# A bias band added to attention scores: two 128-column products in a row, or two 64-column products side by side

## The chip, the cores and the metric

The kernel runs on the 8 cores of one Trainium2 chip, two dies of four cores each. Every core does the same program on its own data, without talking to the others. The metric is device microseconds of the slowest core, from one execution. Within a core five engines run their own instruction streams and meet at semaphores: TensorE (matrix products, "PE" in the profile, its weight loads "PEld"), VectorE (DVE), ScalarE (ACT), GpSimd (POOL) and SyncE (SP), which issues the DMAs.

## The reference

The input x has the shape (4, 64, 64, 1024): batch, channel, feature, time. There are two layers, each adding its result to x.

```
x = x + attention(group_norm(x))
x = x + gate(group_norm(x))

attention: xi  = w_in @ x over channels            (8 heads of 64 features)
           q,k = w_qk @ xi                         (64 features each, per head)
           sim = (q k^T + bias) / sqrt(64)         1024 x 1024 per head
           bias[n, m] = rel_bias[bucket(m - n), head]
           out = w_out @ (softmax(sim) v)
gate:      g = x * sigmoid(x @ W^T + b);  0 where |g| < threshold
```

The bucket of a distance is its own up to 7, grows with the logarithm after that, and from 128 on it is one constant for each sign. So the bias of a score is a constant left and right of the diagonal, except in a band around the diagonal, where it depends on the distance between key and query: on the diagonals of the score matrix it is the same.

## The kernel before, in words

A pair of cores shares a batch element; each of them computes the attention of all 8 heads and, of the second layer, its half of the features. A first phase (until about 70 us) loads x, mixes channels into heads and collects sums and squares for the norm. TensorE's products there are 32 columns wide: a group of four writes to PSUM partitions 0, 32, 64 and 96 (lines 538, 543 and 517), and between the groups come full-width transposes of 128 columns (line 511). All of them are in fp32.

The second phase is the attention. Numbers are held as fp16 heads with fp16 rests, so that sums come out nearly as in fp32. For each head, the function `head` of TensorE walks over eight blocks of 128 keys (j = 0 to 7), and in each block it does in this order: the projection of the next head (line 584, at j = 0 only), pieces of the next head's maxima (`m_use`, lines 613 and 616), the scores of this block (`scores`), and the products of probabilities with values of the block two earlier (`pv`, lines 676, 678, 684). The order is written out by hand in the program; nothing plans it at run time.

`scores` makes a block of 128 keys (the PSUM partitions) by 1024 queries (the columns), in two halves of 512. Each half is a product of 112 rows (line 652: K's head with Q's head, row maxima and the bias's constants), a product of 128 rows (line 653: the cross terms with the rests), and, where the half meets the band, two more products (line 657). The band of key block j covers the queries from 128 (j - 1) to 128 (j + 2), cut at the ends of the half: `band(j, half)` returns the columns, and ten of the sixteen halves of a head have some. The band's values depend on the distance alone, so they lie in DRAM as vectors (`dvec_d`, with a head part and a rest part in fp16), and SP loads them into the tile `D` so that each partition starts one element further on (`hankel`). A product with the reversed identity `rev` (128 by 128, the stationary operand) brings the rows into order and adds them to the scores; l = 0 adds the head part and l = 1 the rest. The product with D of l = 0 and 1 has the full 128 rows and 128 columns of output.

ScalarE then takes the exponential of the half (line 904) and copies the block to fp16 (line 912), VectorE or GpSimd make the rest (lines 1206 and 987), and `pv` uses both. The matmul that closes a half raises `s_rdy`.

The band's tile has two buffers, for even and odd heads. SP's function `load_head` (lines 433 to 448) loads for a head first the head part for the maxima (`DM`, line 441), then, through `between`, the row of maxima of the head before (`load_row`, line 460), and then D (line 448), once all scores of the head two before are done. Behind it in SP's queue stand the copies of Q's and K's heads for the maxima (`copy_heads`, lines 454 and 455), which wait for ScalarE. Before the first scores, SP issues `load_head(0)`, `load_head(1)` and then the loads of the second layer's weights W (line 466). TensorE waits for D at the first block of a head (`d_ld`).

The third phase (from about 340 us) is the second layer, whose large product is line 792.

Of the kernel before, what the change touches and what calls it, by code (L numbers as in the profile page):

```python
# [13 lines left out]
F16 = mybir.dt.float16  # L14
# [5 lines left out]
P = 128  # L20
NC, NF, T = 64, 64, 1024
NH = 8
# [18 lines left out]
BAND = 3 * P  # L41
# [24 lines left out]
def constants():  # L66

    p = np.arange(P)
    c = {}
    rows = (p[:, None] // NH)  # L70
    c["pack32"] = np.concatenate([
        np.eye(P),
        (p[:, None] // GROUP == p[None, :] // GROUP) / GROUP,
        np.ones((P, P)),
        p[:, None] // GROUP == np.arange(P // GROUP)[None, :],
        rows % FC == np.arange(FC)[None, :],
        rows == np.arange(P // NH)[None, :],
        (p[:, None] >= BROW) & (p[:, None] < BROW + TB),
        (p[:, None] >= BROW + TB) & (p[:, None] < KROWS),
        p[:, None] % NH < NH - 1,  # L80
        p[:, None] % GROUP == 0,
        p[:, None] % GROUP == 1,
    ], 1).astype(np.float32)
    n = np.arange(T)
    base = np.zeros((P, T), np.float16)
    krow = np.zeros((KROWS - MROW, T), np.float16)
    krow[0:TB] = 1.0
    for j in range(TB):
        for r in (j, TB + j):
            base[BROW + r] = n < P * j + P // 2  # L90
            krow[BROW - MROW + r] = n // P == j
    of_head = (p[:, None] % NH == np.arange(NH)[None, :]).astype(np.float16)
    c["pack16"] = np.concatenate([np.eye(P, dtype=np.float16)[::-1], base, of_head], 1)
    c["krow"] = krow
    mx = np.zeros((TB, TB, P), np.float16)
    mx[np.arange(TB), np.arange(TB)] = -1.0
    c["mxmask"] = mx.reshape(TB, T)
    nb = BUCKETS // 2
    rel = 255 - np.arange(4 * P)
    m = np.abs(rel)  # L100
    large = nb // 2 + (np.log(np.maximum(m, 1).astype(np.float32) / np.float32(8)) / np.float32(np.log(16.0))
                       * np.float32(8)).astype(np.int32)
    bucket = (rel >= 0) * nb + np.where(m < nb // 2, m, np.minimum(large, nb - 1))
    pick = (np.arange(BUCKETS)[:, None] == bucket[None, :]).astype(np.float32)
    left, right = pick.copy(), pick.copy()
    left[BUCKETS - 1] -= 1.0
    right[nb - 1] -= 1.0
    side = np.zeros((BUCKETS, 2, P), np.float32)
    side[BUCKETS - 1, 0] = side[nb - 1, 1] = (p >= BROW) & (p < KROWS)
    c["bucket"] = np.concatenate([left, right, side.reshape(BUCKETS, 2 * P)], 1)  # L110
    return c

def build(nc, x, x_own, weights, setup_weights, w_qk, W, C, out):
    ctx = ExitStack()
    with ctx:
        def sb(name, shape, dt):
            return ctx.enter_context(nc.sbuf_tensor(name, shape, dt))

        def sem(name):  # L120
            return ctx.enter_context(nc.semaphore(name))

        dvec_d = nc.dram_tensor("bias_vectors", (NH, 2, 2, 512), F16, kind="Internal").ap()
# [7 lines left out]
        wqkL = sb("wqkL", [P, CB, 2 * HF], F16)  # L132
        NP32 = 3 * P + 4 + FC + P // NH + 5
        pack32 = sb("pack32", [P, NP32], F32)
        pack16 = sb("pack16", [P, P + T + NH], F16)
        mxmask = sb("mxmask", [TB, TB, P], F16)
        wt = sb("small_weights", [P, WCOLS + TB + 1], F32)
        kxy = wt[:, 0:32]
# [36 lines left out]
            (0, 4), (4, 12), (12, 28), (28, 30), (30, 31), (31, 33)))  # L175
        assert FC == 8 and m0 + 33 == NP32
        rev, basemask, headcols = pack16[:, 0:P], pack16[:, P:P + T], pack16[:, P + T:P + T + NH]

        AREA = 16384
        area = sb("area", [P, AREA], F32)  # L180
# [5 lines left out]
        def view(words, dt=F32):  # L186
            a = area[:, used[0]:used[0] + words]
            used[0] += words
            assert used[0] <= AREA, used[0]
            return a.bitcast(F16) if dt == F16 else a  # L190
# [37 lines left out]
        QB = [view(T // 2, F16) for _ in range(2)]  # L228
        KB = [view(T // 2, F16) for _ in range(2)]
        V = [view(TB * VW // 2, F16).rearrange("p (k v) -> p k v", k=TB) for _ in range(2)]  # L230
        D = [view(2 * BAND // 2, F16).rearrange("p (l w) -> p l w", l=2) for _ in range(2)]
        DM = [view(BAND // 2, F16) for _ in range(2)]
        P32 = [view(T) for _ in range(2)]
        Phi = [view(T // 2, F16) for _ in range(2)]
# [19 lines left out]
        def bank(k):  # L254
            return ps[:, k, :]
# [37 lines left out]
        d_ld = [sem(f"band_loaded{s}") for s in range(2)]  # L293
# [62 lines left out]
        def wait_turn(eng, prev, cur, i):  # L356

            q = TURNS.index(i) - 3
            if TURNS[q] is None:
                q -= 3  # L360
            if q < 0 and prev is None:
                return
            eng.wait_ge(e_done, (cur if q >= 0 else prev) * 2 * TB + TURNS[q] + 1)
# [18 lines left out]
        def hankel(src):  # L382
            return bass.AP(tensor=src.tensor, offset=src.offset, ap=[[1, P], *[list(d) for d in list(src.ap)[1:]]])

        def piece(p):

            n = min(p, UNITS - 1)
            a, z = (0, CH) if p < UNITS - 1 else (CH // 2 * (p - n), CH // 2 * (p - n + 1))
            return n // TB, n % TB, a, z  # L390
# [11 lines left out]
        def _(sp):  # L402
# [31 lines left out]
            def load_head(h, between=None):  # L434
                s = h % 2
                if h >= 2:

                    sp.wait_ge(m_rdy, (h - 1) * MUSES)
                for side in range(2):
                    src = dvec_d[h:h + 1, side, 0:1, side * 192:side * 192 + 192]  # L440
                    sp.dma_start(DM[s][:, side * 192:side * 192 + 192].unsqueeze(1), hankel(src)).then_inc(dm_ld[s], 16)
                if between is not None:
                    between()
                if h >= 2:
                    sp.wait_ge(s_rdy, (h - 1) * 2 * TB)
                for side in range(2):
                    src = dvec_d[h:h + 1, side, :, side * 192:side * 192 + 192]
                    sp.dma_start(D[s][:, :, side * 192:side * 192 + 192], hankel(src)).then_inc(d_ld[s], 16)

            def copy_heads(h, half):  # L450

# [28 lines left out]
            for p in range(PIECES):  # L480
                cc, e, a, z = piece(p)
# [10 lines left out]
        def _(pe):  # L492
# [35 lines left out]
            for g in range(NG):  # L528
# [7 lines left out]
                for half in range(2):  # L536
                    for j in range(TG):
                        mm = pe.matmul(ps[32 * j:32 * j + 32, 2 * (g % 2) + half, :], kxy,  # L538
                                       tiles[j][:, half * CH:(half + 1) * CH], start=True, stop=True)
                mm.then_inc(mixed, 1)  # L540
                for half in range(2):
                    for j in range(TG):
                        mm = pe.matmul(ps[32 * j:32 * j + 32, 4 + half, :], row_sum,  # L543
                                       tiles[j][:, half * CH:(half + 1) * CH], start=g == 0, stop=False,
                                       skip_group_check=True)
# [4 lines left out]
                if g < NG - 1:  # L550
# [7 lines left out]
                      start=True, stop=True).then_inc(gm_rdy, 1)  # L558
            end_phase(pe, 1)

            for half in range(2):
                for q in range(TB // 2):
# [4 lines left out]
                    for k in range(CB):  # L567
                        mm = pe.transpose(bank(CB * half + k)[:, q * P:(q + 1) * P],
                                          xrT[:, 4 * half + q, k * P:(k + 1) * P], ident)
# [66 lines left out]
            def scores(prev, cur, j):  # L636

                s = cur % 2
                if j == 0:
                    pe.wait_ge(d_ld[s], cur // 2 * 32 + 32)  # L640
                    pe.wait_ge(qk_lo, cur * 2 + 2)
                for half in range(2):
                    if j == 0:
                        if cur:
                            pe.wait_ge(row_ld, 16 * cur)
                        else:
                            pe.wait_ge(row_rdy, half + 1)
                    wait_turn(pe, prev, cur, 2 * j + half)
                    o = turn_bank(2 * j + half)
                    cols = slice(half * CH, (half + 1) * CH)  # L650
                    near = band(j, half)
                    pe.matmul(o, KA[s][0:KROWS, j * P:(j + 1) * P], QA[s][0:KROWS, cols], start=True, stop=False)  # L652
                    mm = pe.matmul(o, KB[s][:, j * P:(j + 1) * P], QB[s][:, cols], start=False, stop=True)  # L653
                    if near:
                        a, z, w = near
                        for l in range(2):
                            mm = pe.matmul(o[:, a:z], rev, D[s][:, l, w:w + z - a], start=False,  # L657
                                           stop=True, skip_group_check=True)
                    mm.then_inc(s_rdy, 1)

# [91 lines left out]
            for b in range(CB // 2):  # L752
                for k in range(TB):
                    mm = pe.transpose(bank(2 * b + k // 4)[:, (k % 4) * P:(k % 4 + 1) * P],
                                      xrT[:, k, b * P:(b + 1) * P], ident)
                mm.then_inc(own_rdy, 1)

            def outproj(cc, k):
# [6 lines left out]
                for l, part in enumerate((KH, KL)):  # L765
# [6 lines left out]
                      start=True, stop=True).then_inc(gm_rdy, 1)  # L772
# [5 lines left out]
            for n in range(PIECES):  # L778
                cc, e, a, z = piece(n)
                s = cc % 2  # L780
# [5 lines left out]
                for k in range(TB):  # L786
# [4 lines left out]
                    for l, (wp, gp) in enumerate(((WH, GH), (WH, GL), (WL, GH))):  # L791
                        mm = pe.matmul(bank(n % 4)[:, 0:z - a], wp[:, k, e * P:(e + 1) * P], gp[s][:, k, a:z],  # L792
                                       start=(k == 0 and l == 0), stop=(k == TB - 1 and l == 2))
# [614 lines left out]
```

## Time and profile before

| what | value |
|---|---|
| median of 2 runs | 535.93 us (535.76 to 536.09) |
| the profiled execution | 536.35 us |
| its span on the slowest core (core 3) | 534.5 us |
| spans of the 8 cores | 530.6 to 534.5 us |
| mean granted clock, each die | 0.914 |
| TensorE busy, instructions | 489.4 us (92%), 3970 |
| line 657, the band's products | 160 matmuls |
| DMAs for the band's tile D | 16 of 96 KB |

The span runs from the first to the last instruction on the core; the time of the execution has a little around it.
### The profile page before, as it was taken

How to read it: one execution, taken by the hardware profiler on the slowest of the kernel's cores; microseconds unless marked ns; L12 is line 12 of the kernel's file. 1: busy time of each engine (PE TensorE's matmuls, PEld its weight loads, DVE VectorE, ACT ScalarE, POOL GpSimd, SP SyncE). 2: the span in 40 equal slices, each digit the busy share in tenths (PEclk: the TensorE clock that was granted, in tenths of full speed). 3: DMA queues.
4: the chain of work that ended last, by engine and by line, in shares of the span. 5: the costliest groups of instructions: out<-in, count | busy, mean ns of one | idle time of the engine just before them, and what ended most of it. 6: DMA issues, size and time to landing. Idle time of an engine off the chain costs nothing.

```text
span 534.5 us, 9740 instructions; the slowest of 8 cores (530.6 to 534.5 us)
## 1 busy us (share of the span) xinstructions
PE 489.4 (92%) x3970; PEld 265.8 (50%) x3970; DVE 352.4 (66%) x522; ACT 311.0 (58%) x450; POOL 159.3 (30%) x125
## 2 busy tenths in 40 slices
PE   0799959889999999999999799689999999999996
PEld 0333444455656656565666477434444444444444
DVE  1588688887877777686989439896654444443224
ACT  2569768566877767677878675754433333433222
POOL 0000055331331515051515131034444444443212
PEclk9889988878888888889999799879999999999999
DMA  7999849911101020101010332001111111111111
GB/s 207 330 333 330 288 41 221 362 74 27 18 11 35 1 44 2 38 8 35 9 37 2 117 121 80 2 0 40 40 60 39 61 39 56 44 40 59 39 60 59
DMA packets 21884, 45.56 MB, mean 85 GB/s; under 512 B 8384, under 2 KB 10944, under 8 KB 20816
## 3 DMA queue, kind: packets, MB, share of 16 engines
q1 hardware_dynamic: 21840, 44.95, 28.1%
q8 instruction: 31, 0.51, 0.4%
q14 instruction: 13, 0.11, 0.1%
HBM read 34.93 MB, written 8.42 MB: 81 GB/s over the span
## 4 chain that ended last, share of the span: by engine, by line
PE 83%; DVE 8%; ACT 4%; DMA 2%; issue 2%; SPq 0%; DVEq 0%; ACTq 0%
PE ps L792 31%; PE ps L584 8%; PE ps L613 6%; PE ps L652 5%; PE ps L653 5%; PE ps L657 4%; PE ps L538 3%; PE ps L676 3%; PE ps L678 3%; PE ps L684 3%; PE ps L543 3%; PE ps L766 2%; DMA xT<-x 2%; PE ps L616 2%; PE ps L511 2%
## 5 line engine op out<-in xcount | busy, mean ns | idle before, releaser
L792 PE MATMUL ps<-area,WH 128*128 128x512 f16 (+1 forms) x528 | 154.1, 375 | 0.0
L987 POOL TENSOR_TENSOR area<-area 128x1024 f16<-128x1024 f32 x24 | 51.6, 2150 | 159.6 <-ACT area L912 159.6
L792 PE MATMUL ps<-area,WL 128*128 128x512 f16 (+1 forms) x264 | 98.9, 374 | 0.0
L1189 DVE TENSOR_REDUCE mxp<-ps 128x1 f32<-128x512 f32 x128 | 83.5, 684 | 16.8 <-PE ps L616 14.8
L912 ACT ACTIVATE area<-area 128x1024 f16<-128x1024 f32 x64 | 67.6, 1057 | 29.4 <-PE ps L684 28.5
L792 PEld LDWEIGHTS ps<-area,WH 128*128 128x128 f16 x528 | 52.0, 98 | 60.1 <-issue 1.9
L904 ACT ACTIVATE area<-ps 128x512 f32<-128x512 f32 x128 | 70.8, 589 | 17.0 <-PE ps L657 10.4
L1206 DVE TENSOR_TENSOR area<-area 128x1024 f16<-128x1024 f32 x40 | 52.9, 1323 | 19.5 <-ACT area L912 18.2
L1040 POOL TENSOR_TENSOR yT<-xrT,xT 128x512 f32<-128x512 f32 (+1 forms) x32 | 40.0, 1251 | 82.2 <-DVE xrT L1342 82.2
L1340 DVE TENSOR_TENSOR xrT<-area,yT 128x512 f32<-128x512 f32 (+1 forms) x33 | 28.9, 877 | 46.4 <-ACT yT L961 45.8
L652 PE MATMUL ps<-area 112*128 112x512 f16 x128 | 54.4, 425 | 3.6 <-DMA area<-max_row 3.5
L613 PE MATMUL ps<-area 112*128 112x512 f16 x128 | 52.9, 422 | 1.9 <-DVE area L1177 1.2
L653 PE MATMUL ps<-area 128*128 128x512 f16 x128 | 54.5, 425 | 0.0
L943 ACT ACTIVATE area<-xT,nmr,rstd 128x512 f32<-128x512 f32 x32 | 25.6, 812 | 42.8 <-DVE xT L1302 42.7
L961 ACT ACTIVATE yT<-ps,small_weights 128x512 f32<-128x512 f32 (+1 forms) x33 | 22.2, 672 | 41.4 <-PE ps L792 41.4
L1028 POOL TENSOR_TENSOR area<-area 128x512 f16<-128x512 f32 x28 | 32.5, 1160 | 44.6 <-DVE area L1316 24.1
L676 PE MATMUL ps<-area 128*128 128x65 f16 x512 | 42.7, 199 | 1.8 <-issue 1.1
L584 PE MATMUL ps<-area,wqkH 128*128 128x512 f16 x128 | 42.5, 417 | 0.4 <-DVE area L1165 0.4
L676 PEld LDWEIGHTS ps<-area 128*128 128x128 f16 x512 | 38.4, 102 | 8.5 <-issue 6.7
L678 PE MATMUL ps<-area 128*128 128x66 f16 x512 | 42.5, 200 | 0.0
L792 PEld LDWEIGHTS ps<-area,WL 128*128 128x128 f16 x264 | 26.0, 98 | 29.9 <-issue 0.8
L1342 DVE SCALAR_TENSOR_TENSOR xrT<-xrT,small_weights 128x512 f32<-128x512 f32 (+1 forms) x33 | 24.3, 735 | 22.6 <-ACT xrT L966 22.6
(161 smaller groups left out, 771.1 us busy)
## 6 DMA issues: line engine op xcount, KB each, us to landing
xT<-x SPq DMA_DIRECT2D x16, 1024.0 KB, 15.0
xT<-x_own SPq DMA_DIRECT2D x8, 1024.0 KB, 17.8
out<-yT SPq DMA_DIRECT2D x31, 256.0 KB, 2.4
xT<-W SPq DMA_DIRECT2D x2, 2048.0 KB, 21.0
WL<-w_qk SPq DMA_DIRECT2D x1, 1792.0 KB, 22.2
area<-bias_vectors SPq DMA_DIRECT2D x16, 96.0 KB, 3.2
area<-area SPq DMA_DIRECT2D x24, 64.0 KB, 2.1
area<-bias_vectors SPq DMA_DIRECT2D x16, 48.0 KB, 3.0
```

The source lines that it names most:

```text
L584: mm = pe.matmul(out_bank, wp[:, k, h * P:(h + 1) * P], xs[:, k, half * CH:(half + 1) * CH], start=(k == 0 and l == 0), stop=(k == CB - 1 ...
L613: mm = pe.matmul(MB, QA[s][0:KROWS, i * P:(i + 1) * P], KA[s][0:KROWS, half * CH:(half + 1) * CH], start=True, stop=True)
L652: pe.matmul(o, KA[s][0:KROWS, j * P:(j + 1) * P], QA[s][0:KROWS, cols], start=True, stop=False)
L653: mm = pe.matmul(o, KB[s][:, j * P:(j + 1) * P], QB[s][:, cols], start=False, stop=True)
L676: pe.matmul(otile(i, 0, NF + 1), Phi[j % 2][:, cols], V[s][:, j, 0:NF + 1], start=(j == 0 and i % 4 == 0), stop=False, skip_group_check=True)
L678: pe.matmul(otile(i, 0, OW), Phi[j % 2][:, cols], V[s][:, j, VHI:VW], start=False, stop=False, skip_group_check=True)
L792: mm = pe.matmul(bank(n % 4)[:, 0:z - a], wp[:, k, e * P:(e + 1) * P], gp[s][:, k, a:z], start=(k == 0 and l == 0), stop=(k == TB - 1 and ...
L904: nc.scalar.activation(P32[j % 2][:, half * CH:(half + 1) * CH], turn_bank(2 * j + half), ACT.Exp, scale=SCALE).then_inc(e_done, 1)
L912: nc.scalar.activation(Phi[j % 2], P32[j % 2], ACT.Copy).then_inc(hi_done, 1)
L987: nc.gpsimd.tensor_tensor(Plo[j % 2], P32[j % 2], Phi[j % 2], ALU.subtract).then_inc(lo_pool, 1)
L1189: nc.vector.tensor_reduce(mxp[:, i, half:half + 1], MB, AX.X, ALU.max).then_inc(m_free, 1)
L1206: nc.vector.tensor_tensor(Plo[j % 2], P32[j % 2], Phi[j % 2], ALU.subtract).then_inc(lo_done, 1)
```

## The change

The tile D gets another layout. Before, partition p holds the band's row p, once for the head part and once for the rest, side by side along the free axis. After, partitions 0 to 63 hold the head part and 64 to 127 the rest, and along the free axis lie the rows 0 to 63 (e = 0) and 64 to 127 (e = 1). A product over all 128 partitions with a stationary operand of 64 columns (`rev_both`: the 64 by 64 reversed identity, twice, one over the other) then adds head and rest in one go, for 64 keys. The product of e = 0 writes to PSUM partitions 64 to 127, that of e = 1 to 0 to 63. The number of products and their count of moving columns stay. D is loaded by four DMAs for each head instead of two, of 64 partitions each; the constant `rev_both` travels with `pack16`, which grows by 64 columns.

```
@@ constants()
-    c["pack16"] = np.concatenate([np.eye(P, dtype=np.float16)[::-1], base, of_head], 1)
+    rev = np.eye(P, dtype=np.float16)[::-1]
+    c["pack16"] = np.concatenate([rev, base, of_head, np.tile(rev[P // 2:, 0:P // 2], (2, 1))], 1)
@@ build()
-        pack16 = sb("pack16", [P, P + T + NH], F16)
+        pack16 = sb("pack16", [P, P + T + NH + P // 2], F16)
+        rev_both = pack16[:, P + T + NH:P + T + NH + P // 2]
-        D = [view(2 * BAND // 2, F16).rearrange("p (l w) -> p l w", l=2) for _ in range(2)]
+        D = [view(2 * BAND // 2, F16).rearrange("p (e w) -> p e w", e=2) for _ in range(2)]
+        def hankel_halves(src):
+            return bass.AP(tensor=src.tensor, offset=src.offset, ap=[[1, P // 2], [P // 2, 2], [1, 192]])
@@ load_head(), on SP
                 for side in range(2):
-                    src = dvec_d[h:h + 1, side, :, side * 192:side * 192 + 192]
-                    sp.dma_start(D[s][:, :, side * 192:side * 192 + 192], hankel(src)).then_inc(d_ld[s], 16)
+                    for l in range(2):
+                        src = dvec_d[h:h + 1, side, l:l + 1, side * 192:side * 192 + 192]
+                        sp.dma_start(D[s][l * P // 2:(l + 1) * P // 2, :, side * 192:side * 192 + 192],
+                                     hankel_halves(src)).then_inc(d_ld[s], 16)
@@ scores(), on TensorE
-                    pe.wait_ge(d_ld[s], cur // 2 * 32 + 32)
+                    pe.wait_ge(d_ld[s], cur // 2 * 64 + 64)
...
                         a, z, w = near
-                        for l in range(2):
-                            mm = pe.matmul(o[:, a:z], rev, D[s][:, l, w:w + z - a], start=False,
+                        for e in range(2):
+                            keys = slice(P // 2 * (1 - e), P // 2 * (2 - e))
+                            mm = pe.matmul(o[keys, a:z], rev_both, D[s][:, e, w:w + z - a], start=False,
                                            stop=True, skip_group_check=True)
```

## Rows read from the trace of the kernel before

**Rows 1.** The page: its first line, and busy us with share and count of instructions.
```profile
span 534.5 us, 9740 instructions; the slowest of 8 cores (530.6 to 534.5 us)
...
PE 489.4 (92%) x3970; PEld 265.8 (50%) x3970; DVE 352.4 (66%) x522; ACT 311.0 (58%) x450; POOL 159.3 (30%) x125
```

**Rows 2.** Stretches: us, busy of each engine, then PEclk, DMA share, GB/s.
```profile
126.00:156.00 30.00, 30.00 (x309) 17.89 (x307) 23.69 (x33) 21.50 (x32) 9.07 (x6) 0.81 0.13 20
...
245.00:272.00 27.00, 26.28 (x321) 16.50 (x318) 23.05 (x32) 21.35 (x33) 9.08 (x6) 1.00 0.13 23
...
298.00:338.00 40.00, 32.69 (x389) 25.23 (x390) 23.63 (x39) 23.83 (x36) 6.81 (x3) 0.91 0.30 107
108.00:126.00 18.00, 17.69 (x194) 11.29 (x195) 14.43 (x21) 14.36 (x20) 6.95 (x5) 0.75 0.09 34
```

**Rows 3.** Line 657: ns min/median/max, first and last start, forms.
```profile
L657 PE MATMUL ps<-area,pack x160: 217/306/524, 99.9 to 332.2; 128*128 128x256 f16 x64, 128*128 128x384 f16 x64, 128*128 128x128 f16 x32
```

**Rows 4.** Chain that ended last (start, us, what), then timeline around one pair.
```profile
162.74 0.26 PE ps L657 x2
...
164.87 0.40 PE ps L657 x2
...
252.84 0.33 PE ps L657 x2
...
254.73 0.38 PE L653 MATMUL ps<-area 128*128 128x512 f16 x1
254.95 0.32 PE L657 MATMUL ps<-area,pack 128*128 128x384 f16 x1
```

**Rows 5.** Timeline of TensorE, first phase: groups of four, side by side.
```profile
44.58 0.64 PE L538 MATMUL ps<-xT,small_weights 128*32 128x512 f32 x4
...
45.04 0.61 PE L538 MATMUL ps<-xT,small_weights 128*32 128x512 f32 x4
...
45.47 0.61 PE L538 MATMUL ps<-xT,small_weights 128*32 128x512 f32 x4
```

**Rows 6.** The same, full-width matmuls ahead of 44.58.
```profile
43.84 0.82 PE L511 MATMUL ps<-pack,area 128*128 128x128 f32 x6
...
44.38 0.27 PE L511 MATMUL ps<-pack,area 128*128 128x128 f32 x1
```

**Rows 7.** The same, from 32-wide to full width.
```profile
43.25 0.38 PE L517 MATMUL ps<-area,small_weights 128*32 128x256 f32 x1
43.56 0.33 PE L511 MATMUL ps<-pack,area 128*128 128x128 f32 x1
...
43.73 0.49 PE L511 MATMUL ps<-pack,area 128*128 128x128 f32 x3
```

**Rows 8.** The same at a granted clock of 0.5.
```profile
26.47 0.42 PE L511 MATMUL ps<-pack,area 128*128 128x128 f32 x1
26.82 1.08 PE L538 MATMUL ps<-xT,small_weights 128*32 128x512 f32 x4
```

**Rows 9.** Timeline of SP's queue in head 6.
```profile
273.69 1.06 SPq L448 DMA_DIRECT2D area<-bias_vectors  x2
275.42 0.49 SPq L454 DMA_DIRECT2D area<-area  x1
```

**Rows 10.** The page's DMA issues: count, KB each, us to landing.
```profile
xT<-W SPq DMA_DIRECT2D x2, 2048.0 KB, 21.0
...
area<-area SPq DMA_DIRECT2D x24, 64.0 KB, 2.1
```

**Rows 11.** Timeline: W's loads, W's first reader, the copies' reader in head 6.
```profile
76.25 4.12 SPq L466 DMA_DIRECT2D xT<-W  x2
...
114.54 1.04 ACT L885 ACTIVATE WH<-xT 128x1024 f16<-128x1024 f32 x1
...
280.35 0.38 PE L613 MATMUL ps<-area 112*128 112x512 f16 x1
```

**Rows 12.** Line 511: what ended TensorE's idle time before it (us, times).
```profile
  issue: 6.8, 8
```

## The prediction

> **What bounds the kernel now.** First the page's head and busy shares [rows 1]: core 3 is the slowest with a span of 534.5 us, the fastest core has 530.6, so one core speaks for all. TensorE shows 92% against 66% for VectorE and 58% for ScalarE. A share of the whole span says nothing of the stretch that the change touches, the attention heads between 108 and 338 us, so the table of stretches comes next [rows 2]. From 126 to 156 us, which is head 1, TensorE is busy for all 30 of 30 us at a granted clock of 0.81; heads 2 to 4 show the same picture. At 245 us the clock is 1.00 and TensorE is busy for 26.28 of 27 us (head 5; head 6 is alike). Head 0 has 17.69 of 18, head 7 only 32.69 of 40, with waits at its start and for ScalarE and VectorE in between. So a nanosecond added to or taken from TensorE in heads 1 to 6 moves the end by a nanosecond, in heads 0 and 7 by a part of one.
>
> **What the change touches.** The band is line 657: 160 matmuls, 64 of 384 columns, 64 of 256, 32 of 128 [rows 3], so ten pairs in each head (four, four and two). The chain of what ended last runs through the pairs in the middle heads [rows 4]: at full clock two of 384 columns take 0.33 us, at 0.81 they take 0.40 and two of 256 take 0.26; in proportion 0.13 for two of 128. Nothing is lost before them: line 653 starts at 254.73, line 657 at 254.95, 0.22 later [rows 4], which is 512 columns at full speed; the weights for 657 were loaded meanwhile.
>
> **What it removes.** The matmuls stay as many, but each fills 64 of the array's 128 output columns, and the two of a pair go to different halves. If the halves run at once a pair costs one matmul. Saved per head at 0.81: 4 x 0.20 + 4 x 0.13 + 2 x 0.065 = 1.45 us; at full clock (0.81 of that) 1.19. Do they run at once? The first phase has the nearest case, four products of 32 output columns each, side by side: four of 512 columns start at 44.58, the next fours at 45.04 and 45.47 [rows 5], in steps of 0.46 and then 0.43. One fp32 matmul of 128 columns and full width takes 0.11 (six from 43.84 to 44.38, 0.54 for five steps) [rows 6], so 512 columns would take 0.44. Four cost what one does; I take full overlap.
>
> **What it adds: two changes of the array's shape around every pair.** What stands before and behind the pair (lines 652, 653, 613, 676) fills all 128 columns. The first phase alternates shapes too, and every change there has a stall. Entering [rows 6]: the steps of line 511 are 0.11, but the first 32-wide matmul comes at 44.58, 0.20 behind the last at 44.38: 0.09 too much. Then the second group comes 0.46 behind the first, where 0.43 is the steady step [rows 5]: 0.03 for weights that could not be loaded ahead. Leaving [rows 7]: line 517's last matmul of 256 columns, twice 0.11, starts at 43.25 and line 511 at 43.56, 0.31 later: 0.09 too much. Its second matmul comes at 43.73, 0.17 later instead of 0.11: 0.055 for an unhidden load of 128 fp32 columns. There and back 0.27 us, at full clock, in fp32. For the new pair I take 0.094 twice, 0.03 for the load of 64 fp16 columns (the 32 fp32 ones of the row are two passes, so as many), and for the return 0.025, half of 0.055, as fp16 is one pass (bounds 0 and 0.055). Sum 0.243. At half clock [rows 8] the entry is 26.47 to 26.82, 0.35, where 128 columns are worth 0.21 (twice 0.11, less rounding): a stall of 0.14. Between 0.094 and 0.14, at 0.81 in proportion to the clock's period, I take 0.104: 0.273 for there and back.
>
> The Trainium skill (TensorEngine Tiling (Array Packing), Restrictions) states that column tiling turns fast weight loading off, and TensorE: Matmul & The Clock Gate (LDWEIGHTS) gives columns divided by 1.2, an estimated 53 ns for 64 columns where the row gives 0.03 us. By that page the sum would be some 2 us higher. No row before the change shows such a load, and the row is used.
>
> **Sum.** Heads 1 to 4: 10 x 0.273 - 1.45 = +1.28 us each; heads 5 and 6: 10 x 0.243 - 1.19 = +1.24 each; together +7.6. Heads 0 and 7: between 0 and +1.25 each, since a part hides behind ScalarE and VectorE; half of it, +1.25 for both. Total +8.8 us.
>
> **What I cost at nothing.** The band's 16 loads of 96 KB become 32 of 48 KB. SP issues two in 1.06 us, so two more take 1.06 again. Behind them in SP's queue stand the copies of Q and K. In head 6, where it is tightest, the loads are issued at 273.69 and the first copy at 275.42 [rows 9]; it would go at 275.81, 0.4 us late, and lands 2.1 us after its issue, about 278; its reader, line 613, starts at 280.35 [rows 10, 11]. Were that cover gone, 0.4 us would show in a head. The row of maxima is issued ahead of the band loads in the program. At the start four more loads (2 us of SP) stand ahead of W's, now at 76.25; W takes 21 us to land and its first reader starts at 114.54 [rows 10, 11], 17 us of cover. The pieces of 384 bytes stay as many, and 16 KB more constants are 6% of one 290 KB load. TensorE's wait for the band goes from 32 to 64 for data that landed a head earlier; nothing queues at it.
>
> The profiled execution took 536.35 us (span 534.5); +8.8 gives 545.1. The median of the runs is 0.4 lower: **544.7 us**.
>
> **Rivals.** Let p be the price of there and back. Six heads count in full and two by half, so the change is 70 x p - 9.5 us, and the forecast has p about 0.26.
> (a) *The stall does not occur here.* In the first phase each change of shape coincides with a wait: line 511 waits for its bank and for ScalarE's copies, line 538 for a load of x. If these made the gaps, p is near 0: 536 - 9.5 = 526.4 us. For it: those waits are in the code. Against: the gap came out alike (0.09) in either direction, and of line 511's idle time 6.8 us end in "issue" [rows 12], no engine or load. Chance 0.10. The Trainium skill gives this result too (TensorE: Matmul & The Clock Gate, Measured speedup vs the span model): a pack spans one matmul plus about 4 ns for each further tile, and a switch is not in that sum.
> (b) *The stall is longer, and the kernel slower by over 2%.* The place is the same, line 657's first matmul and the one behind the pair. A 512-column matmul lasts 0.38 while the next starts after 0.22 [rows 4]. If each switch waited for that whole tail of 0.16 and both loads stood open (0.03 + 0.055), p is 0.405, the change +18.9 and the time 555. It decides from p = 0.29. For it: 0.14 at half clock, and loads that are only inferred. Against: line 511's matmul (0.27 long, 0.11 a step) has the same tail of 0.16, and its switch costs 0.09 [rows 6]. Chance 0.20. The halves running one after the other would come to the same: +9.3 more, 554; 0.03.
> (c) *The clock.* The granted clock is 0.81 in head 1 and 1.00 in head 5, with TensorE as busy [rows 2], so something besides its busy share sets it. If the emptier array kept full clock through the heads, 19% of the four heads' 120 us, 23 us, would come back: 545 - 23 = 522. Against: no row ties it to this line. Chance 0.05.
> Forecast: 0.62.
>
> **How the numbers follow.** Lower bound of the forecast: p = 0.19 (no open loads), heads 0 and 7 free: 60 x 0.19 - 8.2 = +3.2, so 539. Upper: half-clock stalls, p = 0.335 with the loads above: +14, 550. The range 538 to 553 takes in a part of (b), whose prices lie between 0.29 and 0.405, and leaves out (a), (c) and (b)'s upper end, 0.2 together. Against 2% (10.7 us, about what a measurement of this kernel tells from no change): faster is (c) and a sliver of (a), 0.06; slower is (b)'s 0.23 and the forecast's top with 0.10, 0.33; within 2% the rest, 0.61.
>
> **What would show it.** Line 657 as 128 by 64 with pairs whose starts lie under 0.02 us apart; from line 653 to the pair 0.32 us at full clock instead of 0.22; from a pair of 384 to the next full-width matmul about 0.28 instead of 0.33; heads 1 to 4 longer by 1.3 us each. No stall shows (a), stalls of 0.16 show (b), starts one matmul apart show that the halves don't overlap, a granted clock other than 0.81 between 126 and 245 us shows (c). The forecast is also wrong if line 613 comes to wait for SP's later copies.

## The result, and the profile after

The changed kernel takes 542.1 us (median), the kernel before 536.1 us, timed beside it; the ratio is 1.012, with a 95% interval of 1.008 to 1.016. That is 6 us more, within 2%, and inside the range on record; the forecast had 8.8. The profiled execution took 545.0 us.

Lines after the constants moved: 584 is now 591, 613 and 616 are 620 and 623, 652 and 653 are 659 and 660, the band's 657 is 665, 676 and 678 are 684 and 686, 684 is 692; SP's loads of D are line 454, its copies of Q and K 461 and 462.

From the page after: its head, line 620's group (busy, mean ns, idle before it and what ended that), and the DMA issue of the copies (count, KB each, median us to landing):

```profile
span 543.2 us, 9756 instructions; the slowest of 8 cores (536.3 to 543.2 us)
PE 497.8 (92%) x3970; PEld 253.0 (47%) x3970; DVE 352.6 (65%) x522; ACT 311.8 (57%) x450; POOL 159.1 (29%) x125
...
L620 PE MATMUL ps<-area 112*128 112x512 f16 x128 | 53.3, 424 | 4.6 <-DMA area<-area 3.6
...
area<-area SPq DMA_DIRECT2D x24, 64.0 KB, 4.0
```

Against [rows 1] two things stand out. TensorE's count is the same and its busy time 8.4 us higher (the page before is core 3's, this one core 6's). And one core is alone: core 6, whose page this is, has 543.2 us, the other seven lie between 536.3 and 539.0. Its copies land 4.0 us after their issue, where [rows 10] had 2.1, and TensorE waits 3.6 us for them at line 620; on cores 1 and 7 it is 1.1 and 1.3, on the others at most 0.7.

The band itself, on core 3 at a granted clock of 0.81 (timeline of TensorE: start, us, instruction), and then at full clock:

```profile
162.63 0.44 PE L659 MATMUL ps<-area 112*128 112x512 f16 x1
162.89 0.44 PE L660 MATMUL ps<-area 128*128 128x512 f16 x1
163.26 0.33 PE L665 MATMUL ps<-area,pack 128*64 128x256 f16 x2
163.51 0.43 PE L659 MATMUL ps<-area 112*128 112x512 f16 x1
...
253.52 0.38 PE L660 MATMUL ps<-area 128*128 128x512 f16 x1
253.82 0.30 PE L665 MATMUL ps<-area,pack 128*64 128x256 f16 x2
254.06 0.39 PE L659 MATMUL ps<-area 112*128 112x512 f16 x1
```

Read the starts. At full clock a product of 512 columns takes 0.22 [rows 4], but the pair comes 0.30 to 0.31 behind line 660: an **entry stall** of 0.09. From the pair to the next full-width product it is 0.24, where 256 columns at full speed are worth 0.11: 0.13 too much, the **exit stall** with what loads stay open. At 0.81 the entry is 0.37 against 0.26, 0.10 too much, the exit 0.25 against 0.13, 0.12 too much. Averaged over all pairs of core 3 in its middle heads, the entry stall is 0.104 at 0.81 and 0.09 at full clock, the exit stall 0.125 at either, whatever full-width product follows. A pair of 256 columns is one record of 0.33 for two products; they run side by side.

What that makes of a head is read from the chain that ended last, by the starts of the projection (24 matmuls, once a head); the pieces between the lines shown are left out, here and below. Before, core 3:

```profile
155.91 6.30 PE ps L584 x24
185.78 6.30 PE ps L584 x24
...
245.40 5.18 PE ps L584 x24
271.58 5.20 PE ps L584 x24
```

After, core 3 at 0.81 and then core 0 at full clock:

```profile
156.50 6.30 PE ps L591 x24
187.22 6.30 PE ps L591 x24
```

```profile
247.97 5.18 PE ps L591 x24
274.95 5.20 PE ps L591 x24
```

The **period of a head** goes from 29.87 to 30.72 us at 0.81 and from 26.18 to 26.98 at full clock: +0.85 and +0.80, where the prediction had +1.28 and +1.24.

In many executions, most of all in those of the experiments, some cores run the heads at 0.81 and others at full clock, and which ones changes from one to the next; so the experiments are compared by the period of a head at one clock, and the medians stand beside.

To see all ten bands of a head, take for each the time from the start of the last full-width product before it to the start of the first behind it (the two steps read above), and add up the ten: 5.51 us before and 6.37 after at 0.81 (+0.86, the whole growth of the head), 4.57 and 5.53 at full clock (+0.96). This sum is called the **band time** below.

### The profile page after: what moved, and what is told of

Its sections match the earlier page's. It is cut to its first block, busy times and chain, and to the rows that moved or that the text cites. A ratio compares the mean times of both kernels' runs of the same rounds, so it can differ in the third digit from the quotient of the medians.

```text
span 543.2 us, 9756 instructions; the slowest of 8 cores (536.3 to 543.2 us)
## 1 busy us (share of the span) xinstructions
PE 497.8 (92%) x3970; PEld 253.0 (47%) x3970; DVE 352.6 (65%) x522; ACT 311.8 (57%) x450; POOL 159.1 (29%) x125
## 4 chain that ended last, share of the span: by engine, by line
PE 79%; DVE 7%; DMA 5%; ACT 4%; issue 2%; SPq 2%; DVEq 0%; ACTq 0%
PE ps L800 31%; PE ps L620 6%; PE ps L659 5%; PE ps L591 5%; PE ps L660 5%; PE ps L545 3%; PE ps L665 3%; DMA area<-area 3%; PE ps L684 3%; PE ps L550 3%; PE ps L686 3%; PE ps L692 2%; PE ps L774 2%; PE ps L623 2%; DMA xT<-x 2%
## 5 line engine op out<-in xcount | busy, mean ns | idle before, releaser
L1214 DVE TENSOR_TENSOR area<-area 128x1024 f16<-128x1024 f32 x40 | 51.6, 1290 | 20.7 <-ACT area L920 19.2
```

Of the source, the lines that this page charges most:

```text
L1214: nc.vector.tensor_tensor(Plo[j % 2], P32[j % 2], Phi[j % 2], ALU.subtract).then_inc(lo_done, 1)
```

## The experiments

Theory 1 was the prediction's: the halves overlap in full, and each there and back costs p, now 0.22 to 0.23. Its rivals were that the loads or SP's queue make the time, that the halves overlap in part only, and that a nanosecond of TensorE's is not one at the end.

**e1: the loads alone.** The kernel before, with D in its old layout, but loaded by four DMAs of 64 partitions (r = 0: rows 0 to 63, r = 1: 64 to 127).

```
                 for side in range(2):
...
-                    sp.dma_start(D[s][:, :, side * 192:side * 192 + 192], hankel(src)).then_inc(d_ld[s], 16)
+                    for r in range(2):
...
+                        sp.dma_start(D[s][r * P // 2:(r + 1) * P // 2, :, side * 192:side * 192 + 192],
+                                     hankel64(src)).then_inc(d_ld[s], 16)
```

> The products of before (two of full width, head and rest), but the band's tile is loaded as in the changed kernel by four DMAs of 64 partitions for each head instead of two of 128. Theory A (the change of the array's shape makes the loss; the loads cost at most the late copies of Q and K on some cores): 536 to 537.5 us, line 613 waits for the copies by 0 to 2 us on single cores, the copies land in 2.5 to 4 us instead of 2.0. Rival B (the loss is in SP's queue and the loads): 540 to 542 us, as slow as the changed kernel.

Chain of e1, core 3:

```profile
145.19 5.18 PE ps L589 x24
171.37 5.18 PE ps L589 x24
```

The period is 26.18, as before. With all cores at full clock it took 517.4 and 518.9 us, where the kernel before took 518.5 (and 515.8 to 517.7 on the chip of the later runs). Four loads instead of two cost the head nothing, so the 0.8 us per head come from TensorE's products. But the copies behind them landed in 2.3 to 2.7 us instead of 2.0 to 2.3, and TensorE waited 1.9 and 2.1 us for them on cores 2 and 7: the late copies come with the four loads, whatever the products are.

**e2: the copies ahead of the loads.** The changed kernel, with `load_band(h)` for heads 2 to 7 moved behind `copy_heads(h, 1)`.

> The changed kernel, but from head 2 on SP issues the four loads of the band behind the copies of Q and K for the same head instead of ahead of them. Theory A: the copies land in 2.0 us again, line 620 waits for them on no core, the slowest core comes nearer to the others; 540 to 541 us against 542.1 of the changed kernel, as the shape changes stay. Rival B: 536 to 537 us.

Chain of e2, core 3:

```profile
124.37 5.18 PE ps L597 x24
151.36 5.18 PE ps L597 x24
```

The copies are back at 2.0 us, and no core waits for them by more than 0.4 us. The period stays at 26.99: the head's growth is not the queue's. With all cores at full clock it took 525.6, 525.8 and 527.2 us. The 540 to 541 expected was for heads at 0.81, and no time here stands against it; whether the end gains is asked again in e10.

**e3: both products on the same 64 columns.**

```
-                            keys = slice(P // 2 * (1 - e), P // 2 * (2 - e))
+                            keys = slice(0, P // 2)
```

> The changed kernel, but both 64-column products of a pair write the same 64 output columns, so that they can't run side by side; the other 64 keys get no band, and these get the sum of both. Theory A (the two halves do run at once in the changed kernel, which saves one product in each pair): the second product starts one product's time behind the first (0.16 us for 384 columns at full clock), and heads 1 to 4 take 30.72 + 1.45 = 32.2 us; in all some 9 to 10 us more than the changed kernel, 551 to 552. Rival C (they don't overlap; their starts in the records mislead): 542, as the changed kernel.

Chain of e3, core 0 at 0.81:

```profile
190.42 6.30 PE ps L591 x24
222.56 6.30 PE ps L591 x24
```

At 0.81 the period is 32.14, 1.42 over the changed kernel's, and the band time 7.78 against 6.37, +1.41. The prediction had 1.45 saved by the overlap, so **the overlap is full**, and the 1.45 of its sum is measured as 1.41. The executions with cores at 0.81 took 547.9 and 550.0 us (551 to 552 were expected). At full clock the band time grows by 1.16 (1.19 forecast), but the period only by 0.75, to 27.73. Something else took 0.4 us of it; this is the first sign that at full clock a head is not bound by TensorE alone.

**e4: one product a band.** The kernel before with `for l in range(1)`.

> The kernel of before without the product that adds the rest of the band (l = 1), at full width, so no change of shape. It shows what half of the band's time on TensorE is worth at the end. Theory A: heads 1 to 4 take 29.87 - 1.45 = 28.4 us, heads 5 and 6 1.2 less each, half of that in heads 0 and 7: 9 to 10 us less than before, 526 to 527. Rival D (other engines take over as the bound once TensorE has less to do): 530 to 534.

Chain of e4, core 3 at full clock, and TensorE's waits there before line 676 (total us, times, longest):

```profile
175.50 5.18 PE ps L584 x24
201.44 5.18 PE ps L584 x24
```

```profile
PE ps L676 <- issue: 6.8, 6, 1.2
```

A miss that says much. 1.45 us of work went at 0.81, and the head became 1.02 shorter (28.85 on core 0); at full clock 1.19 went, and it became 0.24 shorter. Three executions with cores at 0.81 took 530.5 to 531.3 us, where 526 to 527 were expected: rival D came true. In place of the work stands idle time, most of it before line 676, the first product of the head's probabilities with values; at full clock TensorE also waits 0.36 us a head at line 613 for VectorE's maxima (line 1189).

The kernel before has the wait at line 676 too: at full clock one in each head, 0.72 us, which is 0.48 after the change (timeline of TensorE, core 3, before in heads 5 and 6, and then after):

```profile
256.80 0.19 PE L676 MATMUL ps<-area 128*128 128x65 f16 x1 [0.72 <-issue]
...
282.98 0.19 PE L676 MATMUL ps<-area 128*128 128x65 f16 x1 [0.65 <-DVE xrT L1215]
```

```profile
259.68 0.19 PE L684 MATMUL ps<-area 128*128 128x65 f16 x1 [0.48 <-issue]
```

The profile names what ends it only in some heads, as in the second line: VectorE's line 1215, which reads the previous head's output out of PSUM (`o_done` in the code). Its end fits everywhere: 256.70 in head 5, 0.10 us before line 676 starts, and the same 0.10 in every head of cores 0 and 3 that has the wait, in the kernel before, after the change and in e3 to e9. The copy to fp16 of the probabilities that line 676 reads had ended at 254.01, 2.8 us before, so it is not that. The chain that ended last shows what stands ahead of line 1215 (before, core 0, head 6):

```profile
277.42 1.06 ACT area L912
278.51 1.23 DVE area L1206
280.18 1.00 DVE xrT L1215
```

After the last copies of the projection ScalarE takes the exponential of block 0 and copies it to fp16; VectorE makes the rest of that block (line 1206) and only then reads out the previous head's output. None of this shrinks with the band. In head 5 VectorE had stood idle for 0.81 us ahead of line 1206, with the previous head's last product done at 252.4: its own order puts the read-out behind the rest. Whether a read-out ahead of it would remove the wait was not tried.

**e5: fewer changes of shape.** In the changed kernel the bands of both halves of a block run behind both halves' scores where both have one (j = 3 and 4), so there are 8 groups a head instead of 10, with the same products:

```
+                        waiting.append((o, near))
...
+                    if half == 0 and j in (TB // 2 - 1, TB // 2):
+                        continue
+                    for o, (a, z, w) in waiting:
...
```

> The changed kernel with the full-width products of both halves first and the two pairs behind each other where both halves of a block have a band (j = 3 and 4): 8 changes of shape there and back in a head instead of 10, everything else as it is. If a change there and back is worth 0.23 us at 0.81 and 0.21 at full clock, as the trace of the changed kernel shows, a head takes 30.72 - 0.46 = 30.26 us at 0.81 and about 26.98 - 0.4 = 26.6 at full clock. If the price hangs on the columns of the pair or on what stands behind it, and not on the change, a head stays at 30.7 and 27.0.

Chain of e5, core 0 at 0.81:

```profile
154.53 6.30 PE ps L591 x24
184.79 6.30 PE ps L591 x24
```

The period is 30.26, and 26.55 on core 3 at full clock: two changes there and back less give 0.46 and 0.43, so **p is 0.23 at 0.81 and 0.22 at full clock**. The executions took 535.9 to 538.7 us; the kernel before took 534.7 and 536.6 beside them with cores at 0.81, too few to say whether the end gained.

**e6: the scores 64 wide too.** Each product of lines 659 and 660 becomes two of 64 output columns side by side, so that the bands no longer change the shape against them; 8 changes remain a head.

```
+                    for e in range(2):
+                        pe.matmul(o[e * 64:(e + 1) * 64, :], KA[s][0:KROWS, j * P + e * 64:j * P + (e + 1) * 64],
+                                  QA[s][0:KROWS, cols], start=True, stop=False)
```

> The changed kernel with all products of the scores in 64-column pairs, the two of 512 columns too, so that the shape changes only at the borders of a block's scores: 8 there and back in a head. If pairs of 512 run side by side and their weights load behind the running ones, it is as the kernel with the pairs together: 30.26 us for a head at 0.81, 26.6 at full clock. If a 64-column load is open, 0.03 us for each of 32 more pairs: 31.2 and 27.5.

Timeline of e6, core 3 (0.81):

```profile
162.28 0.44 PE L591 MATMUL ps<-area,wqkL 128*128 128x512 f16 x1
162.64 0.46 PE L660 MATMUL ps<-area 112*64 112x512 f16 x2
162.92 0.44 PE L663 MATMUL ps<-area 128*64 128x512 f16 x2
163.18 0.31 PE L669 MATMUL ps<-area,pack 128*64 128x256 f16 x2
163.32 0.44 PE L660 MATMUL ps<-area 112*64 112x512 f16 x2
163.58 0.44 PE L663 MATMUL ps<-area 128*64 128x512 f16 x2
163.95 0.21 PE L688 MATMUL ps<-area 128*128 128x65 f16 x1
```

The stall has moved with the change of shape: 0.36 from line 591 to the first 64-wide pair and 0.37 out of the last, but 0.26 into the band and 0.14 out of it, the bare time of its columns. So neither the band's operands nor its size make the stall. The period is 30.27 and at full clock 26.53, e5's to 0.01, and e5 has as many changes. So the 64-column loads of 32 more pairs cost next to nothing: 0.02 us in the step behind an entry (0.28 from 162.64), which a shorter exit (0.11 instead of 0.125) gives back. The end was 538.7 and 539.2 us, with cores at 0.81.

**e7: all products of the blocks 64 wide.** As e6, and maxima (lines 620, 623) and probabilities times values (684, 686, 692) as well.

> The changed kernel with every product of the heads in 64-column pairs (scores, maxima, probabilities by values), all but the projection and the transposes: one or two changes of shape in a head. If loads of 64 columns hide as those of 128 do, TensorE has 1.45 us less to do in a head than before the change and pays 0.2 to 0.5: 28.7 to 28.9 at 0.81 and about 26.0 at full clock, where ScalarE's chain after the projection holds it; that would beat both kernels. If the loads of a pair follow each other (0.03 each at full clock, 0.055 for a pair of 66-column products that take 0.03 now), the 192 products by values of a head get 0.025 each more: 31 us at full clock, 35 at 0.81.

With all cores at full clock the period is 26.17 (core 3), that of the kernel before, although the band's columns cost half and hardly any stall is left: as in e4, the wait for VectorE's read-out (before line 695 here) holds the head. At 0.81 no head of e7 was profiled. The end was 522.1 and 522.8 us with the heads at full clock, against 515.8 for the kernel before beside them; line 621 waits 1.1 to 2.9 us for late copies, and the rest of the difference was not traced. That it would beat both kernels was a miss: it beats the changed one alone (524.1 and 524.9 in e11).

**e8: one more change there and back.** Behind every pair a full-width product of 8 columns and a 64-wide one of 8:

```
+                        pe.matmul(o[:, a:a + 8], rev, D[s][:, 0, w:w + 8], ...)
+                        mm = pe.matmul(o[0:64, a:a + 8], rev_both, D[s][:, 0, w:w + 8], ...)
```

> The changed kernel with one more change there and back behind each pair: an 8-column product of full width and an 8-column product of 64 (both add something to the first columns of the band that the reference has not). Ten more changes there and back in a head, each with two products that are next to nothing (0.01 us): if the change is the price, a head gets 2.3 to 2.7 us longer at 0.81 (33.0 to 33.4) and 2.2 to 2.5 at full clock (29.2 to 29.5). If the price came from the pair's columns or from the wait for its result: under 0.5 us.

Timeline of TensorE and then chain of e8, core 3 at full clock:

```profile
184.40 0.30 PE L665 MATMUL ps<-area,pack 128*64 128x256 f16 x2
184.63 0.18 PE L667 MATMUL ps<-area,pack 128*128 128x8 f16 x1
...
184.87 0.39 PE L659 MATMUL ps<-area 112*128 112x512 f16 x1
```

```profile
178.85 5.18 PE ps L591 x24
207.56 5.18 PE ps L591 x24
```

From the pair to the next product of the scores it is 0.47 now instead of 0.24. The band time goes from 5.53 to 7.88: 0.235 for each change there and back, as expected. The period grows only by 1.73: nothing is left of the wait before line 687, which in the changed kernel is 0.64 us a head (from start to start; the 0.48 of the row above begins at the end of the record before), so that much was used up first. The band's growth of 2.2 to 2.5 was expected in the head as well, and there it was a miss, by the same cover as in e3. The head at 0.81 was not profiled.

**e9: e7, copies first, and the band's zero columns cut** (both products of a pair of 384 columns become 320; in the shorter pairs only one of the two gets 64 columns less, so that the pair stays as long).

> All products of the heads in 64-column pairs, with SP's copies of Q and K ahead of the band's loads, and each 64-column band product cut to the 320 columns in which its 64 keys can have a band value. No change of shape inside a head, copies landing in 2.0 us, 0.13 us less for the bands of a head at 0.81. Theory: a head takes 28.4 to 28.8 us at 0.81 against 29.87 before (TensorE's work goes down by 1.58, of which some 1.0 to 1.4 can be used before the chain through ScalarE and VectorE holds it), and 26.0 to 26.2 at full clock, where that chain holds it already (26.17 before): 530 to 532 us where the kernel before takes 535 to 536, and the same within 2 us where both run at full clock. If the chain holds at 0.81 as well, 535.

Chain and, behind it, timeline of e9, core 0 at 0.81:

```profile
125.35 6.30 PE ps L597 x24
154.41 6.30 PE ps L597 x24
```

```profile
162.31 0.24 PE L703 MATMUL ps<-area 128*64 128x65 f16 x2
162.35 0.24 PE L707 MATMUL ps<-area 128*64 128x66 f16 x2
162.38 0.49 PE L714 MATMUL ps<-area 128*64 128x66 f16 x16
```

At 0.81 the period is 29.06, 0.81 under the kernel before: here the band at half price does pay. But 28.4 to 28.8 was expected: at 0.81, too, line 703 now waits for VectorE's read-out and starts 0.10 us behind it. At full clock the period is 26.17, nothing. At the end 534.2 us stand against 536.3 (ratio 0.997, 0.994 to 1.000), 2 us less, where 530 to 532 was expected. Head 2 on core 0 took 30.63 instead of 29.06, and on four other cores 0.3 to 0.9 us more than its neighbours; the cause stays open.

**e10 and e11: do the late copies set the end?** e10 is e2's kernel, e11 the changed one unaltered, both beside the same executions of the kernel before.

> The same kernel as e2 (the changed kernel with the copies of Q and K ahead of the four band loads in SP's queue), timed against the kernel before and beside the changed kernel in the same call. Theory 1, the late copies set the slowest core: in the changed kernel's profile core 6 has 3.6 us of TensorE waiting for copies and a span of 543.2 us where the seven others have 536.3 to 539.0. Without these waits the slowest core falls among the others: the ratio to the kernel before would be that of the heads, (535.9 + 4 to 5) / 535.9 = 1.008 to 1.009, and line 626 would wait for no copy. Theory 2, the slowest core comes from other things (the wait for the row of maxima, the half-clock stretch behind it): the ratio stays at 1.012, as in the changed kernel, and within its interval of it.

> The changed kernel once more, unaltered, on the same chip as e10, so that the two are compared over the same runs of the kernel before. Its ratio was 1.012 (1.008 to 1.016) on another chip; both theories expect 1.010 to 1.014 here. Theory 1 expects line 620 to wait for copies by 1 us or more on at least one core, and the median to be some 2 us above e10's; theory 2 expects no difference of medians above 1 us.

Core 5 of e11, TensorE's wait for the copies, which land 3.7 us after their issue there:

```profile
PE ps L620 <- DMA area<-area: 4.8, 4, 1.9
```

The waits are real: 4.8 us on this core (heads 1 and 2 took 28.4 and 27.9 us instead of 26.98) and 2.8 on core 4. In e10 the copies land in 2.0 to 2.1 us and no core waits for them. But the medians are 539.1 (e10) and 538.6 (e11), the kernel before 535.3. So theory 1 of that pair falls for the median: in most executions the slowest core was one at 0.81, and those end at 536 to 538 us in either kernel, whether or not others wait for copies. With all cores at full clock e10 took 523.5 us once, e11 524.1 and 524.9, the kernel before 516.3 and 517.7 (ratio of e11 1.014, 1.007 to 1.022): there the copies may cost about 1 us, but one execution against two doesn't show it.

## Why the prediction came out as it did

**What bounds the kernel.** Right for what the change adds at 0.81: band time +0.86, period +0.85. Too strong at full clock, and for what is removed at 0.81 as well (e4: 1.45 taken, 1.02 gained). The step "a nanosecond added or taken in heads 1 to 6 moves the end by a nanosecond" rested on 26.28 busy of 27 us [rows 2]; the 0.72 us that were missing are one wait a head for the chain through ScalarE and VectorE that ends in the read-out of the previous head. Added work is covered by it up to 0.6 to 0.9 us, removed work only lengthens it (e4: 1.19 taken, 0.24 gained). The rivals' prices, 70 x p - 9.5, were therefore no end times either: had the stall not occurred (a), the gain at full clock could not have been 1.19 a head, since e4, which takes the same columns away, gained 0.24, and at 0.81 not 1.45 but 1.02.

**What it removes.** Right as work of TensorE: 1.45 and 1.19 were forecast, e3 measured 1.41 and 1.16. Full overlap was read from [rows 5], and it holds for two of 64 columns.

**What it adds.** The mechanism was right, one term was mis-sized: p was 0.273 and 0.243, measured are 0.23 and 0.21 to 0.22. The entry was forecast at 0.104 and 0.094 and is 0.104 and 0.09. The miss lies behind it: exit with both open loads was taken as 0.17 and 0.149, and measured is 0.125, at either clock. The two open loads, 0.055 at full clock, came from fp32 rows [rows 5, 7]; in fp16 at most 0.03 of them is there. Ten times 0.043 is 0.43 us a head, the difference between 1.28 and 0.85. At full clock the term accounts for 0.28 of the 0.44 between 1.24 and 0.80, and the wait above covers the other 0.16. That fp32 counts double is shown for columns (0.43 against 0.22 for 512), not for loads. Rows that come after a wait or in another type bound a term; I used them as its value.

The Trainium skill states that column tiling turns fast weight loading off (TensorEngine Tiling (Array Packing), Restrictions), and by the formula of TensorE: Matmul & The Clock Gate, LDWEIGHTS, a load of 64 columns is an estimated 53 ns. The runs don't bear that out as open time. In e9, from 162.31 to 162.38, two pairs of 65 and 66 columns, each with two such loads, pass in 0.07 us, the pace of the full-width products before the change.

**The sum over the heads.** Core 0, whose span grew from 533.2 to 537.7 us, part by part (by starts of projections):

| part | forecast | measured |
|---|---|---|
| until head 0 | 0 | +0.7 |
| head 0 | +0.6 | +0.8 |
| heads 1 to 3 | +3.8 | +2.6 |
| head 4 | +1.3 | +0.4 |
| head 5 | +1.2 | +0.6 |
| heads 6, 7 and the rest | +1.9 | -0.6 |
| all | +8.8 | +4.5 |

Head 4 is half priced because the 0.81 stretch ends at 245 us in both kernels: what is late then runs at full clock. In head 7 something comes back behind the wait for the row of maxima (3.3 us at line 652 before, 3.2 at line 659 after). Stretches of core 0 (us, busy of each engine, PEclk, DMA share, GB/s), before and after:

```profile
298.00:304.00 6.00, 4.62 (x34) 2.68 (x35) 0.49 (x1) 2.11 (x3) 0.00 (x0) 0.53 0.77 293
```

```profile
306.00:310.00 4.00, 4.00 (x37) 2.14 (x38) 0.56 (x1) 2.67 (x4) 0.00 (x0) 0.59 1.01 424
```

Before, the products behind that wait ran at half clock from 299.4 to about 305; after, from 305.9 to about 309.2. By estimate, some 2.4 us less at half speed give back 1.2. What starts and ends that stretch was not tried, and the rest of this row of the table was not traced.

**What was costed at nothing.** TensorE's wait for the band showed no cost. The start was +0.7 on core 0, but from -0.9 to +1.5 over the eight cores, so that no cost of it is told from their scatter. The step on the copies failed: it was priced by SP's time alone (0.4 us late, cover until line 613). SP's four loads take 2.5 us, where two took 1.06 [rows 9] (timeline of SP, core 3):

```profile
127.79 2.53 SPq L454 DMA_DIRECT2D area<-bias_vectors  x4
```

and the copies behind them take longer in flight, up to 5.7 us on core 6 (its chain, and the timeline of its TensorE):

```profile
281.28 5.68 DMA area<-area
```

```profile
287.31 0.38 PE L620 MATMUL ps<-area 112*128 112x512 f16 x1 [2.18 <-DMA area<-area]
```

This is the sign that the prediction named for being wrong there, and it came, on some cores of some executions. In the profiled one it makes a part of what sets core 6 apart; the other cores stand at +2.9 to +5.0. Up to the start of head 6 core 6 is level with core 1 (275.9 and 276.0 us); from there it takes 267.3 us against 263.0. Its 2.18 us of waiting is followed by a granted clock of 0.5 from 288.2 to 291.6, where core 1 has 1.00, and the half-clock stretch behind the row of maxima is 6.8 us long instead of 3.4. Whether the wait brings on the half clock was not tried. For the median e10 shows no effect. The two chips don't disagree: 1.012 (1.008 to 1.016) with the heads at 0.81 on the first, 1.014 (1.007 to 1.022) with all cores at full clock on the second.

**The rivals.** (a) is out: the stall moves with the change of shape (e6), goes with its count (e5, e8), and no wait stands at it. What the Trainium skill states of a pack (TensorE: Matmul & The Clock Gate, Measured speedup vs the span model), one matmul and about 4 ns for each further tile, the trace bears out for the pair itself: the second product starts 3 to 4 ns behind the first. The stalls stand beside it, at the changes of shape. (b) is out: p lies under 0.29 at either clock, and e3 excludes serial halves (priced at +9.3, which by the prediction's own sum is 9.5). (c) is out for this change: 0.81 from 126 to 245 us as before.

## What to carry to other kernels

Two 64-column products side by side cost one, but the change there and back costs 0.22 to 0.23 us in fp16. At full clock 512 columns are 0.22 us, so by estimate a lone pair of 512 just breaks even (no run has one) and a shorter one, as here, loses, unless its neighbours have its shape: count the changes, not the products. Before a nanosecond of an engine is taken as one of the end, look for the one wait a round that [rows 2] hides in its last per cents, and ask which way the edit moves it and which engine's order makes it: the idle time before a product need not be for the operand that it reads. A queue's cost is its issue time and what the transfers behind it lose in flight: both are to be priced.

## What the runs showed of the hardware that was not expected

- In the changed kernel the stall of leaving a 64-wide pair, with its loads, is 0.125 us at 0.81 and at full clock alike, while that of entering is 0.104 and 0.09. It is no constant of the array: out of e6's pairs of 512 columns it is 0.11 and 0.10.
- The granted clock of 0.81 in the heads is not a matter of the kernel alone: the same kernel before took 515.8 to 518.5 us with all cores near 0.97 on average, and 534 to 537 in most executions with one or more cores near 0.915. It goes by pairs of cores: in every execution of this case cores 0 and 1, 2 and 3, 4 and 5, 6 and 7 have the same mean clock to 0.02, also where the pairs of one die differ (e10: 0.916 and 0.920 on cores 4 and 5, 0.971 and 0.975 on 6 and 7). On the first chip the 0.81 stretch ended at 245 us in both kernels, with TensorE as busy after as before it.
- A load of D into 64 partitions costs SP 0.63 us (2.53 for four, in e1 too), more than one into 128 (0.53), for half of the bytes.
